# Keys for the first score stacks sent by ScalarE, with new instruction orders on all five engines

### What is the reference?

```python
# layer 0
q = _ln(q, g_sa, b_sa)
q = q + _mha(q, q, q, sa_wq, sa_wk, sa_wv, sa_wo)          # 16 heads
q = _ln(q, g_qca, b_qca)
k = _ln(k, g_kca, b_kca)
v = _ln(v, g_vca, b_vca)
q = q[..., :D] + _mha(q, k, v, ca_wq, ca_wk, ca_wv, ca_wo)
h = _ln(q, g_out, b_out)
h = jax.nn.relu(h @ ffn_w1.T + ffn_b1) @ ffn_w2.T + ffn_b2
return q + h
...
# layer 1
x = x + _mha(x, x, sa_wq, sa_wk, sa_wv, sa_wo)             # 2 heads
x = x + _swiglu(x, samlp_wg, samlp_wu, samlp_wd)
x = x + _mha(x, y, ca_wq, ca_wk, ca_wv, ca_wo)
x = x + _swiglu(x, camlp_wg, camlp_wu, camlp_wd)
```

### What does the change do?

Two things are in the diff. First, for the first two self-attentions and the first two cross-attentions the six transfers of keys leave SyncE's `stack` and become a new step, `stack_keys`, of ScalarE, with semaphores of its own; it stands between `stack` and `v` in the phase, in three parts, and each part waits for the part of the split that it sends. Second, the strings of `ORDER` are replaced for all five engines. The matmuls, activations and vector operations themselves, their sizes and the bytes of the transfers stay as they were. In the strings, the first of ten lines or fewer are shown for ACT, DVE and PE, and the end for PE.

```diff
+BY_ACT = (("ps", 0), ("ps", 1), ("pc", 0), ("pc", 1))
...
         return (norm_steps("in", b) + [("load", "x", b + 1), ("affine", "in", b), ("proj", kind, b), ("split", kind, b),
-                ("stack", kind, b), ("v", "self", b)])
+                ("stack", kind, b)] + [("stack_keys", kind, b, j) for j in range(3) if (kind, b) in BY_ACT] + [("v", "self", b)])
...
     "SP": (
-        "CZYDLGCGDDGGDDCDCCCCCCCLLZLY"
+        "CCDDGGGGCDDCDDCCCLLCCLLCYYZZ"
     ),
     "POOL": (
-        "CGCGCDAGDAAADGADDAACADAAAAAACACAAACAACAAAAAACAACACCAAAAAACCACAACACAAACAAAAAA"
+        "CCDDGGGGAAAAAACCADDAAACCADDAAAAAAAAACAAAACCCCAAAAAAAACCCAAACCAAAAAAAACAAAAAC"
     ),
     "ACT": (
-        "CCGGCGDGGDGGGDGCGDDEEEEDEEWEEEEWEEGEEWEEWDDCDDCCEEEECEWEEEDWEEEEEEEEWWCEEEEECEEECEEEWEECEEEEEEEWEEEE"
...
+        "CCCCCCCDDDDDDDGGGGGGGGGGGGGGGGGGEEEEEEWEEEEWEEEEWEEEEWCCCCEDDDDEEEWEEEEWEEEEWEEWCCCCDDDDEEEEEEEEEEWE"
...
     "DVE": (
-        "CCGCGGGDDGAADAAGAAAAAAAAAAGDDAAAAAAGADACAAAACADAADACACAAACAAAAADAAAAAAAAAAAAACAAAACAAAAAAAACACAAAAAA"
...
+        "CCCDDDGGGGGGGGAAAAAAAAAAAAAAAAAAAAAAAAAAAAAAAAAACCCCCADDDAAAAAAAAAAAAAAAAAAACCCCCADDDAAAAAAAAAAAAAAA"
+        "AAAAAAAAAAAAAAAAAAAAAAAAAAAAAAAACCCCCAAAAAAAAAAAAAAAAAAACCCCCACCCCAAALLLLLLLLLLLLLLLLLLLLLLLAAAAAAAAA"
...
     "PE": (
-        "CCGGCDGGCGDGDGGAAGAGADAADAAAGAAEEDAEEAAWEEAADAEAEAEEWEAEEEWEEGWAACDAACDAACDACAACEEAADAEEACAAEAWAEAEA"
...
-        "LEAALEEAWAEALLEAAEWAEEACAEAWAEAECLAEACLEEAAWAEEACEEAWAEAECLAAWLAACEAELAEAELAEAECWEEALEECEEWEELLEEWWL"
-        "CLCYCYYCLCLYLCLLCLYLYCLZZLZYZYLLZLZLZYZZZYZLYZZZLZZYZYLYYYLLYZLYZZLZZLLYZYLZYYZYZYLYYZLYZYZY"
+        "CCCCDDDDGGGGGGGGGGGGAAAAAAAAAAAEAAEAEAEAEAWAEAEAEAEAWAEAEAEAEAWAEAEAEAEAWAEACCCCCCEADDDDEAEAWAEAEAEA"
+        "EAWAEAEAEAEAWAEAEAEAAWAACCCCCCADDDDAEAAEAEAEAEAWAEAEAEAEAWAEAEAEAEAWAEAEAEAEAWAEAEAEAEAWAEAEAEAEAWAE"
+        "AEAEAEAWAEAEAEAEAWAEAEAEAEAWCCCCCCCCAEAEAEAEAWAEAEAEAEAWAEAEAEAEAWAEAEACCCCCCEACCCCCCEAWAEALLLLLLLLL"
+        "LLLLLLLLLLLLLLLLLLLLEAEAEAWAEAEAEAEAWAEAEAEAEAWAEAEAEAEAWAEAEAEAEAWAEAEAEAEAWAEAEAEAEAWAEAECCCCCCCCA"
+        "EACCCCCCEAWLLLLLLLLLLLLLLLLLLLLLLLLLLLLAEAEAEAEAWAEAEAEAEAWAEAEAEAEAWAEACCCCCCEAEAEAWAEAEAEAEAWAEAE"
+        "AEAEAWAEAEAEAEAWAEAEAEAEAWAEAEAEAEAWAEAEAEAEAWAEAEAEAEAWAEAECCCCCCCCEAEAEAWAEAEAEAEAWAEAEAEAEAWAEAE"
+        "AEAWAEAEEEWAEEEEWEEEEWEEEWCCCCCCCCYYYYYYYYYYYYYYYYYYYYYYYYYYYYYZZZZZZZZZZZZZZZZZZZZZZZZZZZZZ"
     ),
...
-            return (b + 1) * PRODUCTS * (2 if kind == "ps" else 1) + (max(0, b - 1) if kind != "pc" else 0)
+            return ((b + 1) * PRODUCTS * (2 if kind == "ps" else 1) + (max(0, b - 1) if kind != "pc" else 0)
+                    - PRODUCTS * keys_by(kind, b))
+
+        def keys_by(kind, b):
+
+            return len([x for x in BY_ACT if x[0] == kind and x[1] <= b])
...
-                        if kind != "qs" and K_PART[m] == j:
+                        if kind != "qs" and K_PART[m] == j and (kind, b) not in BY_ACT:
...
+            def stack_keys(kind, b, j):
+                n, c, u = SPLIT_NO[kind, b], CHAIN_OF[kind, b], "self" if kind == "ps" else "cross"
+                k_at = TQ if kind == "ps" else 0
+                if b == 0:
+                    act.wait_ge(stacks_set[u], 2)
+                if (kind, b) in BY_ACT[1:] and j == 0:
+
+                    act.wait_ge(keys_stacked[kind], 16 * PRODUCTS * keys_by(kind, b - 1))
+                if j == 0:
+                    act.wait_ge(first_made[c], n + 1)
+                else:
+                    act.wait_ge(part_made[c], 2 * n + j)
+                for m in range(PRODUCTS):
+                    if K_PART[m] == j:
+                        act.dma_start(k_stack[u][m:P:STEP, b % 2, :, :], part[kind][:, j, k_at:k_at + T_KEYS[u]])\
+                            .then_inc(keys_stacked[kind], 16)
...
                     if u == "self":
                         pe.wait_ge(stacked["ps"], 16 * stacked_by("ps", b))
+                        pe.wait_ge(keys_stacked["ps"], 16 * PRODUCTS * keys_by("ps", b))
                     else:
                         pe.wait_ge(stacked["pc"], 16 * stacked_by("pc", b))
+                        pe.wait_ge(keys_stacked["pc"], 16 * PRODUCTS * keys_by("pc", b))
                         pe.wait_ge(stacked["qs"], 16 * stacked_by("qs", b))
```

More of the change, by code:

```diff
@@ L134, in phase_steps @@
         return (norm_steps("in", b) + [("load", "x", b + 1), ("affine", "in", b), ("proj", kind, b), ("split", kind, b),
-                ("stack", kind, b), ("v", "self", b)])
+                ("stack", kind, b)] + [("stack_keys", kind, b, j) for j in range(3) if (kind, b) in BY_ACT] + [("v", "self", b)])
     if kind == "pc":
         return (norm_steps("ctx0", b) + norm_steps("ctx1", b)
-                + [("load", "c", b + 1), ("affine", "ctx", b), ("proj", kind, b), ("split", kind, b), ("stack", kind, b), ("v", "cross", b)])
+                + [("load", "c", b + 1), ("affine", "ctx", b), ("proj", kind, b), ("split", kind, b), ("stack", kind, b)]
+                + [("stack_keys", kind, b, j) for j in range(3) if (kind, b) in BY_ACT] + [("v", "cross", b)])
     if kind == "qs":
@@ L192 @@
     "SP": (
-        "CZYDLGCGDDGGDDCDCCCCCCCLLZLY"
+        "CCDDGGGGCDDCDDCCCLLCCLLCYYZZ"
     ),
     "POOL": (
-        "CGCGCDAGDAAADGADDAACADAAAAAACACAAACAACAAAAAACAACACCAAAAAACCACAACACAAACAAAAAA"
+        "CCDDGGGGAAAAAACCADDAAACCADDAAAAAAAAACAAAACCCCAAAAAAAACCCAAACCAAAAAAAACAAAAAC"
     ),
     "ACT": (
-        "CCGGCGDGGDGGGDGCGDDEEEEDEEWEEEEWEEGEEWEEWDDCDDCCEEEECEWEEEDWEEEEEEEEWWCEEEEECEEECEEEWEECEEEEEEEWEEEE"
-        "EEEEEEEEWEEWEEGWCEEDEECEECEEWECEWEECWEECEEEEECECEEEEWCEELCEECEEEWEEECLECEEECWEEEEEECEEWLEECEEEECECWE"
@@ L201 @@
-        "WEECLEEWCELELCWCLCEECLEECELECECEECELCEEEEWCEEEELEEWEEELEEEEEEWLEELEEEWEELELCEELEEEWEEEECEECLLEEWEECE"
-        "ECEEEEEEWEELEEWLCYLYCLCLLCYLCLLZYYZYZLZZZLYZZZLYYZLZLYLLYZLZZYZZLLZYYYYZYZYY"
+        "CCCCCCCDDDDDDDGGGGGGGGGGGGGGGGGGEEEEEEWEEEEWEEEEWEEEEWCCCCEDDDDEEEWEEEEWEEEEWEEWCCCCDDDDEEEEEEEEEEWE"
+        "EEEEEEEWEEEEEEEEWEEEEEEEEWEEECCCCCEWEEEEWEEEEWEEEEWECCCCECCCCCCEELLLLLLLLLLLLLLLLLLLEEEEWEEEEEEEEWEE"
+        "EEEEEEWEEEEEEEEWECCCCCECCCCCCELLLLLLLLLLLLLLLLLLLEWEEEEWEEEEWEEEEWCCCCEEEEEEEEWEEEEEEEEWEEEEEEEEWEEE"
@@ L203 @@
+        "EEEEEWCCCCCEEEEEEEEWEEEEEEEEWEEEEEEEEWEEEEEEWCCCCCYYYYYYYYYYYYYYYYYYYZZZZZZZZZZZZZZZZZZZ"
     ),
     "DVE": (
-        "CCGCGGGDDGAADAAGAAAAAAAAAAGDDAAAAAAGADACAAAACADAADACACAAACAAAAADAAAAAAAAAAAAACAAAACAAAAAAAACACAAAAAA"
-        "AAAACAAAAAAAAAAAAAAAAAAAAAACAACAAAAACCAAAAAAAACAACAAAACAAAAAAACCAAAAACAAAAACLAAAAAAACCAAAAACALAAAAAL"
-        "ACAAACAALAACAACAAAAAAACAACALAACACAACLAAALLCLAACALALAAACAACAAACLAAAAAALAAAAALAALAALAALAAAAAAAAACAAAAL"
-        "AACAAAAAACACALAALAALAALALCLCLCLLYCCYLYYLCLLLZZZLZLLZYZLZZZLLLZYLZYYZYYYYZZZZZYLYYLYYZLLZYZLYZYZLYYZY"
+        "CCCDDDGGGGGGGGAAAAAAAAAAAAAAAAAAAAAAAAAAAAAAAAAACCCCCADDDAAAAAAAAAAAAAAAAAAACCCCCADDDAAAAAAAAAAAAAAA"
@@ L209 @@
+        "AAAAAAAAAAAAAAAAAAAAAAAAAAAAAAAACCCCCAAAAAAAAAAAAAAAAAACCCCCACCCCAAALLLLLLLLLLLLLLLLLLLLLLLAAAAAAAAA"
+        "AAAAAAAAAAAAAAAAAAAAAAAAAACCCCCAACCCCALLLLLLLLLLLLLLLLLLLLLLLAAAAAAAAAAAAAAAAACCCCCAAAAAAAAAAAAAAAAA"
+        "AAAAAAAAAAAAAAAAAAAAAAACCCCCAAAAAAAAAAAAAAAAAAAAACCCCCYYYYYYYYYYYYYYYYYYYYYYYZZZZZZZZZZZZZZZZZZZZZZZ"
     ),
     "PE": (
-        "CCGGCDGGCGDGDGGAAGAGADAADAAAGAAEEDAEEAAWEEAADAEAEAEEWEAEEEWEEGWAACDAACDAACDACAACEEAADAEEACAAEAWAEAEA"
-        "EEWAAEEAEAEAAEEAWAEAAAWAACDAACEAEACEAEACEEAAWAEEACAAEAEWAEAECAEEAAWAEEAAAAWAAEEAAEAEEAEAWAEAEAEAEAEA"
@@ L213 @@
-        "EAEAEAEAEAWEAAEWWEAAECAWCEAAECEAECEAEACAEWAEEACAEAWAEAECWAACAACEEAALCEAEACEEAAWAECAEACAEAEWAEAELCAEA"
-        "EAWAEAECALCEAAEWAEAECEAEAAEECAAWAWEAAECAEEALAEEWEAAECEAAEWAACEEAALCEEACAEAECEAACWAEAWAEAECEEAAWACLAE"
-        "AECLCWAACLALCEEAACLAEEALACEAAEWCLAEAECLACLCEAAECLCLAEAEWAEAEALAEAECAWEEAAWAEEAAEALAEAEWEAAAEEAAWAEEA"
-        "LEAALEEAWAEALLEAAEWAEEACAEAWAEAECLAEACLEEAAWAEEACEEAWAEAECLAAWLAACEAELAEAELAEAECWEEALEECEEWEELLEEWWL"
-        "CLCYCYYCLCLYLCLLCLYLYCLZZLZYZYLLZLZLZYZZZYZLYZZZLZZYZYLYYYLLYZLYZZLZZLLYZYLZYYZYZYLYYZLYZYZY"
+        "CCCCDDDDGGGGGGGGGGGGAAAAAAAAAAAEAAEAEAEAEAWAEAEAEAEAWAEAEAEAEAWAEAEAEAEAWAEACCCCCCEADDDDEAEAWAEAEAEA"
@@ new lines @@
+        "EAWAEAEAEAEAWAEAEAEAAWAACCCCCCADDDDAEAAEAEAEAEAWAEAEAEAEAWAEAEAEAEAWAEAEAEAEAWAEAEAEAEAWAEAEAEAEAWAE"
+        "AEAEAEAWAEAEAEAEAWAEAEAEAEAWCCCCCCCCAEAEAEAEAWAEAEAEAEAWAEAEAEAEAWAEAEACCCCCCEACCCCCCEAWAEALLLLLLLLL"
+        "LLLLLLLLLLLLLLLLLLLLEAEAEAWAEAEAEAEAWAEAEAEAEAWAEAEAEAEAWAEAEAEAEAWAEAEAEAEAWAEAEAEAEAWAEAECCCCCCCCA"
+        "EACCCCCCEAWLLLLLLLLLLLLLLLLLLLLLLLLLLLLLAEAEAEAEAWAEAEAEAEAWAEAEAEAEAWAEACCCCCCEAEAEAWAEAEAEAEAWAEAE"
+        "AEAEAWAEAEAEAEAWAEAEAEAEAWAEAEAEAEAWAEAEAEAEAWAEAEAEAEAWAEACCCCCCCCEAEAEAWAEAEAEAEAWAEAEAEAEAWAEAEAE"
@@ L357, in two_layers @@
         stacked = {kind: signal(f"stacked_{kind}") for kind in ("ps", "pc", "qs")}
+        keys_stacked = {kind: signal(f"keys_stacked_{kind}") for kind in ("ps", "pc")}
         ring_made = signal("ring_made")
@@ L609, in split @@
```

(5 more changed lines are left out.)

### What does the profiler show before the change?

One profiled execution on the slowest core, in us unless ns is written; L12 is line 12 of the kernel. 1 busy time (PEld: TensorE's weight loads), 2 busy tenths in 40 slices (PEclk: granted clock), 3 DMA queues, 4 the chain that ended last, 5 costly groups with the idle time before them and its releaser, 6 DMA issues.

```text
span 349.2 us, 6662 instructions
## 1 busy us (share of the span) xinstructions
PE 326.8 (94%) x2464; PEld 190.5 (55%) x2464; DVE 239.7 (69%) x448; ACT 226.3 (65%) x489; POOL 74.3 (21%) x235
## 2 busy tenths in 40 slices
PE   4788999989889999999999999999999999999996
PEld 2553445435334555546565753365556776765785
DVE  7127648987997768888956779876833645576544
ACT  3333473754757766778777658567964775966980
POOL 9234232341232111343212223211100000000000
PEclk9856799999999999999999999899999999999999
DMA  5469414303010000103000301000010000000001
GB/s 175 119 205 296 102 46 111 79 14 90 15 32 9 0 2 2 47 32 91 2 2 0 100 2 47 0 2 2 0 47 3 0 1 0 2 0 2 0 2 45
DMA packets 17455, 15.05 MB, mean 43 GB/s; under 512 B 1936, under 2 KB 16144, under 8 KB 17296
## 3 DMA queue, kind: packets, MB, share of 16 engines
q1 hardware_dynamic: 17424, 14.63, 15.2%
HBM read 5.97 MB, written 0.52 MB: 19 GB/s over the span
## 4 chain that ended last, share of the span: by engine, by line
PE 78%; DVE 12%; ACT 5%; issue 4%; DMA 1%; POOL 0%; SPq 0%; ACTq 0%; POOLq 0%
PE ps L981 13%; PE ps L942 7%; DVE neg_max L775 7%; PE ps L965 6%; PE ps L1008 4%; PE ps L1159 4%; PE ps L1168 4%; PE ps L1151 4%; PE ps L886 3%; PE ps L891 3%; PE ps L1122 3%; PE ps L1134 3%; PE ps L1103 3%; PE ps L961 2%; PE ps L1032 2%
## 5 line engine op out<-in xcount | busy, mean ns | idle before, releaser
L775 DVE TENSOR_REDUCE neg_max<-ps 128x1 f32<-128x512 f32 (+1 forms) x192 | 125.3, 686 | 29.4 <-PE ps L965 16.3
L639 ACT ACTIVATE probs_t<-ps 128x512 f32<-128x512 f32 x192 | 107.0, 598 | 40.1 <-PE ps L942 39.1
L965 PE MATMUL ps<-k_stack_cross,q_stack_cross 64*128 64x512 bf16 x128 | 41.6, 386 | 2.1 <-DVE neg_max L775 1.9
L555 POOL TENSOR_TENSOR neg_part<-neg_max,zeros 128x4 bf16<-128x4 f32 (+1 forms) x48 | 10.7, 223 | 149.9 <-DVE neg_max L775 149.7
L942 PE MATMUL ps<-q_stack_cross,k_stack_cross 64*128 64x256 bf16 x256 | 38.6, 275 | 0.8 <-DVE neg_max L775 0.3
L981 PE MATMUL ps<-probs_t,v_ones_cross 128*32 128x256 f32 x512 | 34.9, 393 | 0.2 <-ACT probs_t L639 0.2
L965 PEld LDWEIGHTS ps<-k_stack_cross,q_stack_cross 64*128 64x128 bf16 x128 | 11.2, 93 | 23.0 <-DVE neg_max L775 14.9
L961 PE MATMUL ps<-k_stack_self,q_stack_self 64*128 64x256 bf16 x128 | 22.3, 289 | 1.4 <-DVE neg_max L775 0.5
L942 PEld LDWEIGHTS ps<-q_stack_cross,k_stack_cross 64*128 64x128 bf16 x256 | 13.7, 94 | 15.7 <-DVE q_stack_cross L758 4.1
L942 PE MATMUL ps<-q_stack_self,k_stack_self 64*128 64x256 bf16 x128 | 20.3, 279 | 1.0 <-DVE q_stack_self L758 0.8
L981 PEld LDWEIGHTS ps<-probs_t,v_ones_cross 128*32 128x32 f32 x512 | 13.9, 110 | 13.4 <-issue 6.3
(11 more groups left out here) (183 smaller groups left out, 589.4 us busy)
## 6 DMA issues: line engine op xcount, KB each, us to landing
k_stack_cross<-part_pc SPq DMA_DIRECT2D x24, 128.0 KB, 2.4
weights<-w_all SPq DMA_DIRECT2D x1, 2048.0 KB, 9.8
q_stack_self<-part_ps SPq DMA_DIRECT2D x24, 64.0 KB, 2.0
k_stack_self<-part_ps SPq DMA_DIRECT2D x24, 64.0 KB, 2.0
q_stack_cross<-part_qs SPq DMA_DIRECT2D x24, 64.0 KB, 2.0
c_in<-ctx_t SPq DMA_DIRECT2D x4, 256.0 KB, 3.9
ctx<-ctx_t SPq DMA_DIRECT2D x4, 256.0 KB, 3.7
weights<-w_all SPq DMA_DIRECT2D x1, 704.0 KB, 4.7
```

Of the source, the lines that this page charges most:

```text
L639: nc.scalar.activation(probs_t[:, n // UNIT % 3, n % UNIT, :, :], ps[:, 2 + n % 2, :].rearrange("p (t q) -> p t q", t=2), ACT.Exp, scale=D ...
L775: nc.vector.tensor_reduce(out, src, AX, ALU.max, negate=True).then_inc(ring_done, 1)
L965: last = mm(ps[:, i % 2, :], q_stack[u][half(h), b % 2, h // 2, p * P:(p + 1) * P], k_stack[u][half(h), b % 2, h // 2, :], start=True, sto ...
```

### What were the times without the change?

| | before |
|---|---|
| median of three runs | 352.23 us |
| the profiled execution | 350.96 us, span 349.2 us |
| mean granted TensorE clock | 0.966 |
| TensorE matmuls busy | 326.8 us (94%), 2464 of them |
| VectorE busy | 239.7 us (69%) |
| ScalarE busy | 226.3 us (65%) |
| GpSimd busy | 74.3 us (21%) |
| the chain that ended last | PE 78%, DVE 12%, ACT 5%, issue 4%, DMA 1% |

### What did the forecast say?

The prediction took TensorE to bound the kernel, its waits filled by the old order. It summed 352 + 80 (layer 1) + 72 (layer-0 phases) + 30 (start) + 45 (attention, clock) = 579, about 580 us, range 515 to 655 us.

### Faster or slower?

The changed kernel takes 668.37 us (median of four runs, 667.34 to 669.15) against 349.92 us for the kernel before in the same comparison: a ratio of 1.91, 95% interval 1.891 to 1.930. The profiled execution took 669.03 us, with a span of 667.2 us. The kernel before ran at two levels in the later comparisons, 345.12 to 348.64 us and 351.60 to 353.06 us, and the ratios of the experiments are taken against its faster runs alone.

The account below looks back on a forecast made before the run.

Parts of the forecast that it names:

- TensorE bounds the kernel, and the old order fills its waits.: Whole kernel before: matmuls busy 34.86 of 35 us from 280 to 315 us, other threads' steps standing in each one's waits.
- Layer 1 alone adds 20 us of idle time a batch, 80 us for four.: Layer-1 batches run alone: 27 us of matmuls a batch with 20 us idle beside them; four batches, +80 us.
- The start gets 30 us longer, from 36 to about 66 us.: Start: four phases in series, with ScalarE issuing transfers between them, take about 66 us instead of 36: +30 us.
- Twelve layer-0 phases lose 6 us each, 72 us.: Attention stretch: twelve layer-0 phases inside it lose some 6 us each: +72 us.
- Attention without filler, and the clock, add perhaps 45 us.: Attention stretches without filler, plus the clock, granted at only 0.76 in the sparse start before: perhaps +45 us.
- the range's top: Sparse blocks: 655 us if the clock falls to 1.2 GHz through them.
- Twenty-four issues on ScalarE take about 15 us of its queue.: ScalarE, mostly in the start: 24 key transfers at about 0.65 us of issue each, ahead of work TensorE waits for.

### Why was the prediction wrong?

The main cause of the outcome: the new instruction orders run each phase and each layer-1 batch as one lone block, with no other thread's steps between its own, in which TensorE waits for VectorE and ScalarE after almost every step, and a TensorE that pauses so often is granted 1.2 GHz for a large part of the time. With only the five orders changed and no transfer moved, the kernel took 666.27 us, against 668.37 us with the whole change and some 350 us before. Of the 318 us that the span grew, 166.6 us is added idle time of TensorE and 151.4 us is the same 2464 matmul instructions taking longer. How much of the 151.4 us is the clock can be estimated: the matmul time of each of the seven stretches of the changed kernel times its granted clock (0.50 for the start, by the durations there) sums to 345 us of work at full speed, against 326.8 x 0.966 = 316 us before. So about 120 us is the clock, and some 30 us is probably matmuls that run by themselves and no longer overlap with others (at a granted clock of 1.00 a pair of 128x256 takes 0.60 us packed and 0.70 us alone); no run separates the two.

The prediction said 580 us, 515 to 655 us, slower with 0.95. The direction and the reason, the order and not the moved transfers, were right. The sum was 88 us short, and its top missed by 13 us. Step by step:

- **"TensorE bounds the kernel, and the old order fills its waits."** Right. Before, matmuls were busy for 94% of the span, now for 72%, while the busy times of the other engines hardly moved.
- **"Layer 1 alone adds 20 us of idle time a batch, 80 us for four."** Close. The four blocks have 70.6 us of idle time: 16.4, 17.3 and 36.9 for the last two together. Their matmuls, set at 27 us a batch, took 36 to 40 us, which belongs to the failed step below.
- **"The start gets 30 us longer, from 36 to about 66 us."** The difference is right, the level is not: the first row maxima begin at 58.5 us instead of 25.9, 32.6 us later. The 36 us of before already held 10 us of attention.
- **"Twelve layer-0 phases lose 6 us each, 72 us."** Close: of the 88.7 us of idle time in the three attention stretches, 66.8 us stands ahead of these phases' matmuls, and 21.9 us ahead of attention's own, which the 45 us below were meant for.
- **"Attention without filler, and the clock, add perhaps 45 us."** This is the step that failed. The idle time was foreseen nearly whole; what was mis-sized is the slowdown of the matmuls themselves, 151.4 us (about 120 of it the clock, by the estimate above) where at most 45 had been set. I treated the low clock as a trait of the sparse start, and counted every matmul of a lone block at the duration that it has in a packed tail. The change makes nearly the whole kernel as sparse as the start: the granted clock is 0.68 to 0.77 in every stretch behind it. The remark that the range's top stands for a clock of 1.2 GHz in the sparse blocks named the mechanism, but its price was not worked out. The profile of before had it: an instruction pair of 128x256 in float32 took 1.22 us at 5.48 us into the start and 0.60 us in the tail.
- **"Twenty-four issues on ScalarE take about 15 us of its queue."** Right as a cost of the queue (3.82 to 4.28 us for each six), small on the path: with the new orders the start is 3.5 us longer than with all transfers on SyncE, and the whole kernel about 2 us, within the spread of the runs. With the old orders it was not small: the same transfers on ScalarE took the kernel to 368.24 us, 6.2% over the kernel before (5.2 to 7.2%), because the keys of the first self-attention then waited behind other work in ScalarE's string and TensorE waited 7.33 us for their stack.

That the clock follows from the pauses, and is no other property of the new order, is shown by adding work: 185 useless matmuls, put into TensorE's waits in the lone blocks, raised the mean granted clock from 0.759 to 0.913, cut the kernel's own matmul time from 478.2 to 373.1 us and the time from 668.37 to 589.34 us. So the clock was worth at least 79 us of the loss, since no other engine's work was altered; the added matmuls stood partly in the way themselves, so its full share is not measured. It cannot be all of the 318 us: the waits of the other engines stay. And making the last two layer-1 batches take turns, with nothing else changed, won 41.6 us, since it shrinks both: of 108.2 us of tail, 36.9 of them idle, it made 70.4 us with 15.9 idle, at a clock of 0.79 in the first 5 us and 0.91 to 0.96 behind them.

The Trainium skill ("TensorE: Matmul & The Clock Gate", section "What's actually happening") says that TensorE rests at half clock and that activity lifts it to full. The run with the filled waits agrees: the output projection went from 1.22 to 0.70 us. Its section "HAM oscillation — how this bites in real kernels" describes a matmul kernel whose pieces run slow again and again because TensorE waits for DMA between them, and advises an order that keeps TensorE warm. The waits on the page are DMA waits of 3 to 5 us; here they are for VectorE, ScalarE and GpSimd, and behind the start of the changed kernel none is longer than 2.8 us, but the granted clock falls all the same, to 0.68 to 0.77. The taking of turns in the tail agrees with the advice, with 41.6 us won by order alone.

### What carries over to other kernels?

When a change takes independent work out of TensorE's waits, price it twice: once for the waits that come open, and once for the matmuls around them, at the duration that the same shape has in a sparse stretch of the profile. In-order engines with several independent chains want those chains in turns; even a plain alternation of two of them gave back 38 of 108 us. And when an engine issues transfers between computing steps, each waits for what its program order puts ahead of it: the same 24 issues on ScalarE cost about 2 us of the kernel, within the spread, in one order and 6.2% in another. Whether a better place in the old order would have made them free was not tried.

### What did the runs show of the hardware that I had not expected?

- Adding 107.4 us of matmuls to the changed kernel made it 79 us faster.
- The record of the granted clock can't be trusted in the start. It stands at 1.00 over the first 58.4 us of the changed kernel, but its matmuls run at the slow speed there: the pair at L920 takes 1.22 us, just as it does where the record says 0.50. Durations of a known shape tell the clock better than the record does. The two rows, at 6.12 us and at 546.31 us, and the window around the second:

```profile
6.12 1.22 PE L920 MATMUL ps<-square,constants 128*128 128x256 f32 x2 [0.54 <-ACT square L606]
...
546.31 1.22 PE L920 MATMUL ps<-square,constants 128*128 128x256 f32 x2 [0.47 <-ACT square L606]
```

```profile
537.60:559.00 21.40, 15.26 (x40) 10.07 (x40) 2.04 (x5) 3.32 (x8) 0.00 (x0) 0.50 0.00 1
```
